# A pipelined attention block: value products for four columns in two slots of a step, transposes and projections in the other six

## The chip, the core and the metric

The kernel runs on one core of a Trainium2 chip. The metric is the time of one execution in device microseconds. The kernel is written for each engine by itself: TensorE (PE, with its weight loads PEld), VectorE (DVE), ScalarE (ACT), GpSimd (POOL) and SyncE (SP) each get a list of instructions that they work through in order, and semaphores are the only thing that holds one list back for another.

## The reference

```python
# x, ctx_1024: (8, 256, 256); 16 heads of 16 columns
x = x + jnp.tanh(g_xattn[0]) * _L0_xattn_ref(_layernorm(x), ctx_1024, ctx_1024, ...)
x = x + jnp.tanh(g_ffn[0]) * _L0_ffn_ref(_layernorm(x), ...)

def _L0_xattn_ref(query, key, value, Wq, bq, Wk, bk, Wv, bv, Wo, bo):
    q, k, v = proj(query, Wq, bq), proj(key, Wk, bk), proj(value, Wv, bv)
    scores = jnp.einsum('bhqd,bhkd->bhqk', q, k) / jnp.sqrt(jnp.float32(D_K))
    p_attn = jax.nn.softmax(scores, axis=-1)
    x = jnp.einsum('bhqk,bhkd->bhqd', p_attn, v)
    return x.transpose(0, 2, 1, 3).reshape(B, S, HEADS * D_K) @ Wo.T + bo

def _L0_ffn_ref(x, ...):
    gf = _global_net(x.mean(axis=1, keepdims=True), ...)
    out = x
    for _ in range(3):
        tf = _coupling_net(out, ...)      # 256 -> 256 -> 128 -> 64 -> 1
        out = out + (0.1 + adaptive_range * (0.7 * gf + 0.3 * tf - 0.5) * 2.0) * _twist(out)
    return out
```

## The kernel before

The eight batches go through a software pipeline of nine steps (`run_steps`). In step st five stages work on five batches: A transposes and projects batch st + 1 (queries, keys), B takes batch st - 1 through the products from which the row maxima are found, and projects its values, C takes batch st - 2 through scores, exp and the products with values, D (batch st - 3) divides by the sums, applies Wo and adds the residual, E (batch st - 4) transposes the state for the FFN. `a`, `b`, `c`, `d`, `e` in the code are the batches of these stages, `At(n)` is batch n by itself.

A step has eight slots j. In each slot TensorE first does `scores(b, c, j)`: eight matmuls on half-height tiles for two columns of b (into `s1_bank`, for max) and of c (into `st_bank`, for exp). After that come other pieces, each under an `if j == ...` in `step`: `times_value_pair` (products with values for two columns, 16 matmuls on 32-wide tiles into `pv_bank`), `transpose_outputs` of half 0 (its bank use is called o_a) and half 1 (o_b), `transpose_normed` (o_n), `transpose_context` (c_in), `transpose_x` (xn), `transpose_state` (x2n), `transpose_max`, `project_v`, `project_k`, `project_y`, `project_q`. Keys, values and Wo are multiplied in parts hi and lo, three products each. VectorE does in each slot the max of b (`max_of`), and between them the lo parts (`low_q`, `low_k`, `split_context` for ct_lo), the division (`norm_outputs` for o_n), the residual (`residual_sum`) and statistics. ScalarE does two exps a slot and copies banks out (`copy_...`, `split_...`).

What waits for what follows from the banks. Scores of a slot wait until exp and max of the slot before have read their banks. Three banks `misc[0..2]` are shared by all other pieces: the table `USES` lists, for each bank, who uses it in which order within a step, with the semaphore that says when the use is over, and `free_bank` waits for the use just before in that list:

```python
for back in range(1, 3 * len(order)):
    name, stage, signal, per, more = order[(i - back) % len(order)]
    at = Step(st.base + (i - back) // len(order)).batch(stage)
```

The probabilities that exp writes lie in four places; exp of column pair j waits for the products of column pair j - 4 (`pv_done`). From step 8 on the FFN's first products (`products`, four for each of three units in steps 8, 9 and the tail) run beside the last batches of attention: `split_hi` on ScalarE and `split_lo` on VectorE make their input from the transposed state. After step 9 (`LAST`) comes the tail with the FFN's layers, two batches a unit.

## Time and profile before

| | us |
|---|---|
| median of 3 runs (lowest, highest) | 261.99 (261.87, 262.78) |
| the profiled execution | 261.96 |
| its span | 260.2 |
| busy: PE, DVE, ACT, POOL | 239.6, 192.8, 168.6, 125.9 |
| of the span | 92%, 74%, 65%, 48% |

The span is the time between the first and the last instruction of the profiled execution; 1.76 us lie around it. Busy times are sums over the whole span. A step in the middle is about 19.5 us long, the nine steps take most of the first 190 us, and the tail the rest.

### The profile page before, as it was taken

What the parts mean: (1) busy time and instruction counts of PE and PEld (TensorE: products, weight loads), DVE (VectorE), ACT (ScalarE), POOL (GpSimd) and SP (SyncE); (2) the same over time, 40 slices, a digit from 0 to 9 for tenths busy, and PEclk for the clock granted to TensorE, in tenths of its full rate; (3) what the DMA queues carried; (4) which work ended last, traced back from release to release, by engine and by line L of the source; (5) the groups of instructions that cost most, each with busy time, mean ns of one, the idle gap of its engine ahead of it and who ended that gap; (6) DMA issues with size and microseconds to landing.
All of it is one profiled execution on the core that took longest, in us unless ns stands there. A gap on an engine that the chain in (4) does not pass through costs nothing.

```text
span 260.2 us, 5753 instructions
## 1 busy us (share of the span) xinstructions
PE 239.6 (92%) x1970; PEld 169.7 (65%) x1970; DVE 192.8 (74%) x478; ACT 168.6 (65%) x362; POOL 125.9 (48%) x194
## 2 busy tenths in 40 slices
PE   7789898999999999999998899999999898999970
PEld 7667665778678678678675567666675665566540
DVE  5589888689989989988986966821422439999876
ACT  2455476567667767767776767767684636765664
POOL 5999935903353343350250430093291799990012
PEclk9999999999999999999999999999999999999995
DMA  5974556254045044033033000000000000000044
GB/s 162 289 244 158 164 153 217 77 164 169 0 145 187 4 144 147 5 120 132 0 124 129 3 3 5 1 3 3 3 1 0 3 0 0 1 0 4 0 161 163
DMA packets 24726, 21.37 MB, mean 82 GB/s; under 512 B 3850, under 2 KB 24666, under 8 KB 24698
## 3 DMA queue, kind: packets, MB, share of 16 engines
q1 hardware_dynamic: 23126, 19.93, 23.4%
q10 hardware_dynamic: 1044, 0.93, 1.0%
q8 instruction: 16, 0.26, 0.4%
q0 software_dynamic: 528, 0.14, 0.4%
q14 instruction: 12, 0.10, 0.1%
HBM read 5.97 MB, written 2.10 MB: 31 GB/s over the span
## 4 chain that ended last, share of the span: by engine, by line
PE 67%; DVE 20%; ACT 4%; DVEq 3%; issue 3%; ACTq 1%; POOL 0%; POOLq 0%
PE bank L646 19%; PE bank L750 11%; PE bank L681 10%; PE bank L800 8%; PE bank L640 6%; PE bank L689 4%; DVE mixed L1607 4%; DVE neg_max L1379 3%; PE bank L777 3%; DVE x L1572 3%; PE bank L968 2%; PE bank L829 1%; DVE uv L1595 1%; PE bank L820 1%; DVEq L1604 1%
## 5 line engine op out<-in xcount | busy, mean ns | idle before, releaser
L1379 DVE TENSOR_REDUCE neg_max<-bank 128x2 f32<-128x512 f32 x128 | 82.0, 683 | 12.9 <-PE bank L681 12.6
L1175 ACT ACTIVATE probs<-bank 128x512 f32<-128x512 f32 x128 | 70.1, 604 | 19.0 <-PE bank L689 17.0
L681 PE MATMUL bank<-k_st,q_st 63*128 63x256 f32 x256 | 47.2, 309 | 3.3 <-ACT probs L1175 2.0
L689 PE MATMUL bank<-q_st,k_st 64*128 64x256 f32 x256 | 47.3, 311 | 0.0
L681 PEld LDWEIGHTS bank<-k_st,q_st 63*128 63x128 f32 x256 | 32.9, 185 | 17.8 <-issue 9.7
L513 POOL TENSOR_TENSOR var_eps<-mean_var_all,eps 128x2 f32<-128x2 f32 x8 | 1.6, 204 | 72.4 <-DVE mean_var_all L1422 72.4
L689 PEld LDWEIGHTS bank<-q_st,k_st 64*128 64x128 f32 x256 | 32.7, 185 | 2.5 <-issue 2.4
L750 PE MATMUL bank<-probs,v_sl 128*32 128x256 f32 x512 | 34.3, 385 | 0.0
L829 PE MATMUL bank<-v_sl,w_sb 128*128 128x512 f32 x48 | 23.6, 614 | 0.5 <-ACT v_sl L1077 0.5
L559 POOL TENSOR_SCALAR xr<-x,mean_var_all,rstd_all 128x256 f32<-128x256 f32 x16 | 22.4, 1405 | 0.0
L750 PEld LDWEIGHTS bank<-probs,v_sl 128*32 128x32 f32 x512 | 13.4, 109 | 10.0 <-ACT probs L1175 0.4
L528 POOL TENSOR_SCALAR xn<-x_in,mean_var,rstd 128x256 f32<-128x256 f32 x14 | 17.0, 1222 | 0.7
L550 POOL TENSOR_SCALAR x2n<-x,mean_var_all,rstd_all 128x256 f32<-128x256 f32 x14 | 17.0, 1224 | 0.7
L513 POOL TENSOR_TENSOR var_eps<-mean_var,eps 128x2 f32<-128x2 f32 x8 | 1.6, 194 | 32.6 <-DVE mean_var L1405 32.6
L564 POOL TENSOR_SCALAR tw<-xr 128x128 f32<-128x128 f32 x32 | 16.9, 550 | 0.7
L646 PE MATMUL bank<-x_t,wq_t 128*128 128x256 f32 x64 | 16.1, 392 | 0.9 <-ACT x_t L1112 0.9
L1084 ACT ACTIVATE probs<-bank,b_sb 128x512 f32<-128x512 f32 x12 | 8.2, 687 | 12.5 <-PE bank L829 12.5
L1077 ACT ACTIVATE v_sl<-bank,b_sb 128x512 f32<-128x512 f32 x24 | 15.2, 687 | 1.7 <-PE bank L820 1.5
L829 PEld LDWEIGHTS bank<-v_sl,w_sb 128*128 128x128 f32 x48 | 8.1, 189 | 9.9 <-issue 6.5
L646 PEld LDWEIGHTS bank<-x_t,wq_t 128*128 128x128 f32 x64 | 11.4, 189 | 3.3 <-DVE wq_t L1334 1.1
L1069 ACT ACTIVATE q_hi<-bank,bqk 128x256 fp32r<-128x256 f32 x16 | 6.8, 471 | 10.4 <-PE bank L646 8.6
L1317 DVE TENSOR_TENSOR ot_lo<-bank,ot_hi 128x512 fp32r<-128x512 f32 x8 | 5.4, 675 | 9.5 <-ACT ot_hi L1151 9.5
(203 smaller groups left out, 529.7 us busy)
## 6 DMA issues: line engine op xcount, KB each, us to landing
q_st<-q_hi SPq DMA_DIRECT2D x32, 128.0 KB, 2.1
k_st<-k_hi SPq DMA_DIRECT2D x30, 128.0 KB, 2.1
x_in<-in_x_dram SPq DMA_DIRECT2D x8, 256.0 KB, 3.1
c_in<-in_ctx_dram SPq DMA_DIRECT2D x8, 256.0 KB, 3.2
q_st<-q_lo SPq DMA_DIRECT2D x16, 128.0 KB, 2.2
k_st<-k_lo SPq DMA_DIRECT2D x16, 128.0 KB, 2.1
out_dram<-x SPq DMA_DIRECT2D x4, 256.0 KB, 2.2
out_dram<-x SPq DMA_DIRECT2D x7, 128.0 KB, 1.8
```

The costliest lines, as they stand in the source:

```text
L528: last = nc.gpsimd.tensor_scalar(xn[:, t, :], x_in[:, a.n(), t, :], mean_var[:, t, 0:1], rstd[:, t:t + 1], ALU.subtract, ALU.mult)
L550: last = nc.gpsimd.tensor_scalar(x2n[:, t, :], x2[:, d.n(), t, :], mean_all[:, d.n(), t:t + 1], rstd_all[:, d.n(), t:t + 1], ALU.subtract, ...
L559: last = nc.gpsimd.tensor_scalar(xr[:, b, t, :], x2[:, b, t, :], mean_all[:, b, t:t + 1], rstd_all[:, b, t:t + 1], ALU.subtract, ALU.mult)
L564: last = nc.gpsimd.tensor_scalar(tw[:, b, :, to * Q:(to + 1) * Q], xr[:, b, :, of * Q:(of + 1) * Q], factor, None, ALU.mult)
L646: last = nc.tensor.matmul(psum, lhs_t, rhs, start=(i == 0), stop=(i == len(pairs) - 1))
L681: return nc.tensor.matmul(psum[:, t * S:(t + 1) * S], q_st[b.ring][rows, j, t * P:(t + 1) * P], k_st[b.ring][rows, j, :], start=True, stop ...
L689: return nc.tensor.matmul(st_bank[e][:, i * S:(i + 1) * S], k_st[c.ring][rows, 2 * g + i, t * P:(t + 1) * P], q_st[c.ring][rows, 2 * g + i ...
L750: last = nc.tensor.matmul(pv_bank[SLOT * i:SLOT * (i + 1), g % 2 * S:(g % 2 + 1) * S], v_sl[:, c.u, t, 4 * g + i, :], probs[:, j % 4, 2 * ...
L800: last = nc.tensor.matmul(uv_psum(n)[:, :], x_part[p % 2][ci][:, k // TC, k % TC * P:(k % TC + 1) * P], w_part[:, ci, :], start=(i == 0), ...
L829: last = nc.tensor.matmul(l2_bank[:, :], w2_sb[:, ci, :], h1[n % 2][:, ci, :], start=(ci == 0), stop=(ci == C - 1))
L1175: nc.scalar.activation(probs[:, j % 4, 2 * e_row:2 * e_row + 2, :].rearrange("p i s -> p (i s)"), st_bank[e_row][:, :], ACT.Exp, scale=DK ...
L1379: nc.vector.tensor_reduce(neg_max[:, j // 4, i, j % 4, :], max_psum(b, j, i)[:, :].rearrange("p (t s) -> p t s", t=TC), AX.X, ALU.max, neg ...
```

## The change

The pieces of a step are dealt out anew. Products with values come for four columns at once, in slots 0 and 4; c_in's transposes go to slot 1 behind V, o_b's and the state's to slot 2, K to slot 3 behind o_n, Y stays in slot 5, o_a (now a step earlier, for c) and xn go to slot 6, Q stays in slot 7. The probabilities have eight places, so exp waits for a batch that is one step back. The memory for that comes from the FFN's buffers, which now lie over buffers of the projections. The uses of the three banks are dealt out anew too, with a list of their own for steps 1 and 2 and some waits written by hand (`TURNS`). VectorE and ScalarE get their pieces at other slots to match. The diff, cut to its core:

```diff
-        probs = sb("probs", [P, 4, 4, S])
+        probs = sb("probs", [P, 8, 4, S])
         o_t = sb("o_t", [P, 2, G, S])
         o_n = sb("o_n", [P, TC, D])
         x_b = sb("x_b", [P, TC, D])
...
@@ -254,44 +258,68 @@
 
 
 
-        USES = [
-            [("o_a", "D", o_normed, 2, 1), ("o_b", "D", o_normed, 2, 2), ("o_nt", "D", ot_lo_done, 1, 1), ("y", "D", x2_done, 1, 1)],
-            [("max1", "C", max_t_copied, 2, 2), ("v", "B", v_done, 1, 1), ("c_t", "A", ct_lo_done, 1, 1),
-             ("k", "A", k_lo_done, 2, 2), ("x2_t", "E", state_ready, 2, 2)],
+        FIRST_USES = [
+            [],
+            [("v", "B", v_done, 1, 1), ("c_t", "A", ct_lo_done, 1, 1), ("k", "A", k_lo_done, 2, 2)],
             [("x_t", "A", x_t_copied, 1, 1), ("max0", "B", max_t_copied, 2, 1), ("q", "A", q_lo_done, 2, 2)],
         ]
-
-        def bank_of(use):
-
-            return next(m for m in range(3) if any(u[0] == use for u in USES[m]))
+        USES = [
+            [("max1", "C", max_t_copied, 2, 2), ("o_b", "D", o_normed, 2, 2), ("o_nt", "D", ot_lo_done, 1, 1),
+             ("max0", "B", max_t_copied, 2, 1), ("o_a", "C", o_normed, 2, 1)],
+            [("c_t", "A", ct_lo_done, 1, 1), ("k", "A", k_lo_done, 2, 2), ("x_t", "A", x_t_copied, 1, 1)],
+            [("v", "B", v_done, 1, 1), ("x2_t", "E", state_ready, 2, 2), ("y", "D", x2_done, 1, 1), ("q", "A", q_lo_done, 2, 2)],
+        ]
+
+        TURNS = {(2, "c_t"): (k_lo_done, 2 * 3), (2, "v"): (q_lo_done, 2 * 3), (2, "max0"): (v_done, 2),
+                 (2, "q"): (max_t_copied, 3), (2, "o_a"): (wo_bv_added, 1), (TAIL, "x2_t"): (uv_done, TP), (TAIL, "y"): (ot_lo_done, B)}
+
+        def bank_for(use, at):
+
+            n = at.base
+            if use == "max1":
+                return pv_bank if n == 0 else misc[0]
+            if use == "max0":
+                return misc[2] if n < 2 else misc[0]
+            if use == "x_t":
+                return misc[2] if n < 3 else misc[1]
...
 
         def free_bank(pe, st, use):
 
-            m = bank_of(use)
-            order = USES[m]
+            turn = TURNS.get((st.base, use))
+            m, order = next((m, order) for m, order in enumerate(FIRST_USES if st.base < 2 else USES) if any(u[0] == use for u in order))
             i = [u[0] for u in order].index(use)
-            for back in range(1, 3 * len(order)):
+            if turn is not None:
+                pe.wait_ge(turn[0], turn[1])
+            for back in range(1, 3 * len(order) if turn is None else 0):
                 name, stage, signal, per, more = order[(i - back) % len(order)]
                 at = Step(st.base + (i - back) // len(order)).batch(stage)
-                if at is not None and at.base == 0 and name == "max1":
+                if at is None or name == "max1" and at.base == 0:
                     continue
...
@@ -312,7 +340,8 @@
             return part[:, w // 2, :, :].rearrange("p c n -> p (c n)")
 
         W_ORDER = (1, 0, 2, 3)
-        FIRST_PRODUCTS = (2, 3, 4, 7)
+        FIRST_PRODUCTS = (2, 3, 6, 7)
+        SECOND_PRODUCTS = (1, 2, 3, 5)
 
         SCALED_BY_ACT = ((2, 0), (2, 1), (5, 0), (5, 1), (4, 1), (6, 0), (6, 1), (7, 0), (7, 1))
         ON_POOL = (4, 0)
...
@@ -902,40 +928,43 @@
                 for j in range(8):
                     scores(b, c, j)
                     if j == 0 and d:
+                        times_value_pair(d, 4)
                         times_value_pair(d, 6)
-                    if j in (2, 4, 6) and c:
-                        times_value_pair(c, j - 2)
-                    if j == 0:
-                        if d:
-                            if d.base == 0:
-                                pe.wait_ge(wo_bv_added, 1)
-                            transpose_outputs(st, d, 0)
+                    if j == 4 and c:
+                        times_value_pair(c, 0)
+                        times_value_pair(c, 2)
+                    if j == 6 and st.base == LAST:
+                        times_value_pair(c, 4)
+                    if j == 1:
                         if c:
                             transpose_max(st, c, 1, "max1")
-                    if j == 1:
                         if b and st.base > 1:
                             project_v(st, b, 0)
                             project_v(st, b, 1)
+                        if a and st.base > 1:
+                            transpose_context(st, a)
+                    if j == 2:
                         if d:
                             transpose_outputs(st, d, 1)
-                    if j == 2 and st.base == LAST:
-                        transpose_state(st, e)
-                    if j == 2 and a and st.base > 1:
-                        transpose_context(st, a)
+                        if e:
+                            transpose_state(st, e)
                     if j == 3:
                         if d:
                             transpose_normed(st, d)
                         if a and st.base > 1:
-                            transpose_x(st, a)
-                    if j == 4:
+                            project_k(st, a)
+                    if j == 5:
                         if b and st.base > 1:
                             transpose_max(st, b, 0, "max0")
+                        if d:
+                            project_y(st, d)
+                        if st.base == 2:
+                            output_bias()
+                    if j == 6:
+                        if c:
+                            transpose_outputs(st, c, 0)
                         if a and st.base > 1:
-                            project_k(st, a)
-                    if j == 5 and d:
-                        project_y(st, d)
-                    if j == 6 and e and st.base < LAST:
-                        transpose_state(st, e)
+                            transpose_x(st, a)
                     if j == 7 and a and st.base > 1:
                         project_q(st, a)
                     if st.base == 1:
...
@@ -1169,47 +1194,46 @@
                     if c:
                         for i in range(2):
                             act.wait_ge(st_ready, c.count(16, 2 * j + i + 1))
-                            if i == 0 and (c.base > 0 or j >= 4):
-                                act.wait_ge(pv_done, c.count(8, j - 3))
+                            if i == 0 and c.base > 0:
+                                act.wait_ge(pv_done, c.count(8, j - 7))
                             e_row = 1 - i
-                            nc.scalar.activation(probs[:, j % 4, 2 * e_row:2 * e_row + 2, :].rearrange("p i s -> p (i s)"),
+                            nc.scalar.activation(probs[:, j, 2 * e_row:2 * e_row + 2, :].rearrange("p i s -> p (i s)"),
                                                  st_bank[e_row][:, :], ACT.Exp, scale=DK ** -0.5).then_inc(exp_done, 1)
                     if j == 0:
                         if d:
                             copy_outputs(d, 1)
+                    if j == 1:
                         if c:
                             copy_max(c, 1, "max1")
-                    if j == 1:
                         if b and st.base > 1:
                             copy_values(b)
-                    if j == 2 and st.base == LAST:
-                        copy_state(e, misc[bank_of("x2_t")])
                     if j == 2 and a and st.base > 1:
                         copy_context(a)
                     if j == 3:
                         if d:
                             copy_normed(d)
                         if a and st.base > 1:
-                            copy_x_t(a)
+                            split_k(a)
                     if j == 4:
+                        if e:
+                            copy_state(e, bank_for("x2_t", e))
                         if c:
                             copy_outputs(c, 0)
-                        if b and st.base > 1:
-                            copy_max(b, 0, "max0")
-                        if a and st.base > 1:
-                            split_k(a)
-                    if j == 7:
-                        if e and st.base < LAST:
-                            copy_state(e, misc[bank_of("x2_t")])
-                        if a and st.base > 1:
-                            split_q(a)
+                    if j == 5 and b and st.base > 1:
+                        copy_max(b, 0, "max0")
+                    if j == 6 and a and st.base > 1:
+                        copy_x_t(a)
+                    if j == 7 and a and st.base > 1:
+                        split_q(a)
...
@@ -1484,18 +1509,20 @@
                     if st.base == 2 and j == 0:
                         dve.wait_ge(k_lo_done, 4)
                         low_k(At(2))
-                    if st.base == 2 and j == 6:
+                    if st.base == 2 and j == 4:
                         output_weight_lo()
-                    if j == 1 and 1 < st.base < B:
-                        if st.base == 2:
-                            dve.wait_ge(q_lo_done, 4)
+                    if st.base == 2 and j == 5:
+                        add_output_bias()
+                    if j == 1 and st.base == 2:
+                        dve.wait_ge(q_lo_done, 4)
                         low_q(At(st.base))
-                    if j == 2 and d:
-                        norm_outputs(d, 1)
-                    if j == 4 and 1 < st.base and st.base + 2 < B:
+                    if j == 1 and 1 < st.base and st.base + 2 < B:
                         input_statistics(At(st.base + 2))
-                    if j == 3 and a and st.base > 1:
-                        split_context(a)
+                    if j == 2:
+                        if d:
+                            norm_outputs(d, 1)
+                        if a and st.base > 1:
+                            split_context(a)
                     if j == 4 and d:
                         split_normed(d)
                     if j == 5 and a and st.base > 1:
@@ -1504,12 +1531,13 @@
                         residual_sum(d)
                     if j == 7 and d:
                         output_statistics(d)
+                    if j == 7 and c:
+                        norm_outputs(c, 0)
                     if st.base == 2 and j == 7:
                         prepare_signs()
-                    if 3 <= st.base <= 6 and j == 5:
-                        split_w1(2 * (st.base - 3))
-                        split_w1(2 * (st.base - 3) + 1)
-                    if st.base == B and j == 1:
+                    if 3 <= st.base <= 6 and j in (1, 3):
+                        split_w1(2 * (st.base - 3) + j // 2)
+                    if st.base == B and j == 0:
                         split_lo(0)
                     if st.base == B and j == 5:
                         split_lo(1)
```

How it moves instructions is seen best in three places.

TensorE, slot 1 of step 2, before: the values of batch 1 (`wkv`, `ct`), between two slots' scores (`k_st`, `q_st`):

```order
L689 MATMUL bank<-q_st_49,k_st_52 128x256
L646 MATMUL bank<-wkv_hi,ct_hi 128x256 [waits k_lo_done]
L646 MATMUL bank<-wkv_hi,ct_hi 128x256
L646 MATMUL bank<-wkv_lo,ct_hi 128x256 x2
L646 MATMUL bank<-wkv_hi,ct_lo 128x256 x2
L646 MATMUL bank<-wkv_hi,ct_hi 128x256 x2
L646 MATMUL bank<-wkv_lo,ct_hi 128x256 x2
L646 MATMUL bank<-wkv_hi,ct_lo 128x256 x2
L681 MATMUL bank<-k_st_53,q_st_50 128x256 [waits exp_done,s1_maxed]
```

After:

```order
L794 MATMUL bank<-ident,max_parts 32x128 [waits max_parts_done]
L675 MATMUL bank<-wkv_hi,ct_hi 128x256 [waits q_lo_done]
L675 MATMUL bank<-wkv_hi,ct_hi 128x256
L675 MATMUL bank<-wkv_lo,ct_hi 128x256 x2
L675 MATMUL bank<-wkv_hi,ct_lo 128x256 x2
L675 MATMUL bank<-wkv_hi,ct_hi 128x256 x2
L675 MATMUL bank<-wkv_lo,ct_hi 128x256 x2
L675 MATMUL bank<-wkv_hi,ct_lo 128x256 x2
L669 MATMUL bank<-ident,c_in 128x128 [waits k_lo_done,c_loaded1]
L669 MATMUL bank<-ident,c_in 128x128 x3
L710 MATMUL bank<-k_st_53,q_st_50 128x256 [waits exp_done,s1_maxed]
```

The first product of V waited for k_lo and now waits for q_lo; max's transposes stand ahead of it and c_in's behind it.

VectorE, slots 1 to 4 of a middle step (step 4), before; `neg_max` are the maxima, `max_parts` their parts for the transposes:

```order
L1379 TENSOR_REDUCE neg_max<-bank 128x2 [waits s1_ready] x2
L1434 RECIPROCAL rden<-bank 128x16 [waits o_tp_ready]
L1438 TENSOR_TENSOR o_n<-bank,rden 128x2x128 [waits rden_done]
L1379 TENSOR_REDUCE neg_max<-bank 128x2 [waits s1_ready] x2
L1317 TENSOR_TENSOR ct_lo<-bank,ct_hi 128x512 [waits ct_hi_done]
L1390 CAST max_parts<-neg_max 128x16 [waits s1_maxed,max_tp_ready]
L1392 TENSOR_TENSOR max_parts<-neg_max,max_parts 128x16
L1379 TENSOR_REDUCE neg_max<-bank 128x2 [waits s1_ready] x2
```

After:

```order
L1404 TENSOR_REDUCE neg_max<-bank 128x2 [waits s1_ready] x2
L1459 RECIPROCAL rden<-bank 128x16 [waits o_tp_ready]
L1463 TENSOR_TENSOR o_n<-bank,rden 128x2x128 [waits rden_done]
L1339 TENSOR_TENSOR ct_lo<-bank,ct_hi 128x512 [waits ct_hi_done]
L1404 TENSOR_REDUCE neg_max<-bank 128x2 [waits s1_ready] x2
L1394 TENSOR_SCALAR uv_hi<-w_sb,sign 128x256
L1415 CAST max_parts<-neg_max 128x16 [waits s1_maxed,max_tp_ready]
L1417 TENSOR_TENSOR max_parts<-neg_max,max_parts 128x16
L1404 TENSOR_REDUCE neg_max<-bank 128x2 [waits s1_ready] x2
```

ct_lo moved from behind the maxima of slot 3 to behind o_n in slot 2, and a piece of the FFN's weights (`uv_hi`) stands behind the maxima of slot 3.

ScalarE, slots 4 to 6 of step 9, before; `probs` are exps, `q_hi` the third FFN unit's input:

```order
L1147 COPY o_t<-bank 128x512 [waits pv_done]
L1062 COPY o_t<-bank 128x512 [waits uv_ready]
L1175 ACTIVATE probs<-bank 128x512 [waits pv_done,st_ready]
L1175 ACTIVATE probs<-bank 128x512 [waits st_ready]
L1058 CAST q_hi<-x_in 128x512 [waits uv_ready,state_ready]
L1058 CAST q_hi<-x_in 128x512
L1175 ACTIVATE probs<-bank 128x512 [waits pv_done,st_ready]
L1175 ACTIVATE probs<-bank 128x512 [waits st_ready]
```

After:

```order
L1172 COPY o_t<-bank 128x512 [waits pv_done]
L1200 ACTIVATE probs<-bank 128x512 [waits pv_done,st_ready]
L1200 ACTIVATE probs<-bank 128x512 [waits st_ready]
L1087 COPY o_t<-bank 128x512 [waits uv_ready]
L1083 CAST q_hi<-x_in 128x512 [waits uv_ready,state_ready]
L1083 CAST q_hi<-x_in 128x512
L1200 ACTIVATE probs<-bank 128x512 [waits pv_done,st_ready]
L1200 ACTIVATE probs<-bank 128x512 [waits st_ready]
```

The copy of the second unit's last product (`o_t` waiting for `uv_ready`) stood ahead of slot 5's exps and now stands behind them, directly ahead of the casts to `q_hi`.

## Rows read from the trace of the kernel before

**Rows 1.** Page, part 1: busy us, share of the span, instructions.

```profile
PE 239.6 (92%) x1970; PEld 169.7 (65%) x1970; DVE 192.8 (74%) x478; ACT 168.6 (65%) x362; POOL 125.9 (48%) x194
```

**Rows 2.** Windows, step 5: length, busy PE, PEld, DVE, ACT, POOL, granted clock, DMA.

```profile
89.60:109.18 19.58, 19.58 (x204) 14.52 (x206) 17.72 (x41) 14.17 (x33) 7.97 (x10) 1.00 0.30 98
```

**Rows 3.** Timeline of TensorE, step 5: start, us, engine, line, operation, count.

```profile
91.92 0.50 PE L646 MATMUL bank<-wkv_hi,ct_hi 128*128 128x256 f32 x2
...
93.97 0.38 PE L681 MATMUL bank<-k_st,q_st 63*128 63x256 f32 x1
...
94.65 1.07 PE L750 MATMUL bank<-probs,v_sl 128*32 128x256 f32 x16
...
94.89 0.83 PE L750 MATMUL bank<-probs,v_sl 128*32 128x256 f32 x12
...
95.65 0.66 PE L640 MATMUL bank<-ident,c_in 128*128 128x128 f32 x4
96.23 0.38 PE L681 MATMUL bank<-k_st,q_st 63*128 63x256 f32 x1
...
96.91 0.66 PE L640 MATMUL bank<-ident,o_n 128*128 128x128 f32 x4
...
97.93 0.38 PE L681 MATMUL bank<-k_st,q_st 63*128 63x256 f32 x1
...
99.28 0.40 PE L750 MATMUL bank<-probs,v_sl 128*32 128x256 f32 x4
99.61 0.28 PE L767 MATMUL bank<-ident,max_parts 128*32 128x128 f32 x1
99.65 0.48 PE L646 MATMUL bank<-ct_hi,wkv_hi 128*128 128x256 f32 x2
...
101.26 0.39 PE L681 MATMUL bank<-k_st,q_st 63*128 63x256 f32 x1
```

**Rows 4.** Timeline of VectorE, step 5.

```profile
94.51 1.29 DVE L1379 TENSOR_REDUCE neg_max<-bank 128x2 f32<-128x512 f32 x2 [0.56 <-PE bank L681]
...
95.99 0.42 DVE L1438 TENSOR_TENSOR o_n<-bank,rden 128x256 f32<-128x256 f32 x1
...
97.97 0.68 DVE L1317 TENSOR_TENSOR ct_lo<-bank,ct_hi 128x512 fp32r<-128x512 f32 x1
98.57 0.17 DVE L1390 CAST max_parts<-neg_max 128x16 fp32r<-128x16 f32 x1
...
105.95 0.73 DVE L1411 SCALAR_TENSOR_TENSOR x<-bank,tanh_g,x_b 128x512 f32<-128x512 f32 x1
```

**Rows 5.** Timelines of VectorE and TensorE, step 7, slot 3.

```profile
135.06 0.42 DVE L1438 TENSOR_TENSOR o_n<-bank,rden 128x256 f32<-128x256 f32 x1
...
135.63 0.63 PE L640 MATMUL bank<-ident,o_n 128*128 128x128 f32 x4 [0.19 <-DVE o_n L1438]
```

**Rows 6.** Timelines of TensorE and VectorE, step 2.

```profile
32.76 0.51 PE L646 MATMUL bank<-wkv_hi,ct_hi 128*128 128x256 f32 x2
...
49.54 0.38 PE L681 MATMUL bank<-k_st,q_st 63*128 63x256 f32 x1
...
33.81 0.87 DVE L1427 SCALAR_TENSOR_TENSOR q_lo<-bank,bqk,q_hi 128x256 fp32r<-128x256 f32 x2
```

**Rows 7.** Timeline of TensorE, step 8, the first FFN product.

```profile
153.11 0.73 PE L800 MATMUL bank<-uv_hi,q_hi 128*128 128x512 f32 x2 [0.42 <-DVE q_lo L1445]
```

**Rows 8.** Timeline of TensorE, step 9, second transposes of values.

```profile
170.47 0.63 PE L777 MATMUL bank<-ident,o_t 128*128 128x128 f32 x4 [0.36 <-DVE o_n L1438]
```

**Rows 9.** Timeline of ScalarE and weight loading, step 9, third unit.

```profile
182.85 1.15 ACT L1058 CAST q_hi<-x_in 128x512 fp32r<-128x512 f32 x2
...
184.86 0.30 PEld L800 LDWEIGHTS bank<-uv_hi,q_hi 128*128 128x128 f32 x2 [0.51 <-DVE q_lo L1445]
```

**Rows 10.** Timeline of TensorE, the tail's start.

```profile
189.47 0.66 PE L777 MATMUL bank<-ident,o_t 128*128 128x128 f32 x4
```

103 lines of the change are left out of this document (53 added, 50 removed).

## The prediction

> **What bounds the kernel now.** I read the page's busy times first: TensorE 92% of the span, VectorE 74% [rows 1]. A share over the whole span hides stages, so I cut the trace at the steps of the software pipeline. In step 5 (89.60 to 109.18) TensorE is busy for all of the 19.58 us, at a granted clock of 1.00, VectorE for 17.72 [rows 2]. So a middle step lasts as long as the list of TensorE's instructions, and a wait put into that list costs its full length. Then TensorE's timeline, from start to start, because the printed durations overlap: a slot's scores take 0.68 (93.97 to 94.65), a pair of value products 1.00 (94.65 to 95.65), four transposes 0.58 (95.65 to 96.23), eight in a row 1.02 (96.91 to 97.93), K 1.61 (99.65 to 101.26), V with four transposes behind it 2.05 (91.92 to 93.97) [rows 3]. A pair is four groups of four matmuls: a group inside takes 0.24 (94.65 to 94.89), the last, with the next operation in another tile shape, 0.33 (99.28 to 99.61) [rows 3].
>
> **The removed switches.** Let a switch of kind cost the 0.09 between those two groups. Two pairs side by side then cost not 2.00 but 2.00 less 0.09 to 0.13: I take 1.88, with 2.00 as the bound if the seam saves nothing. This happens in slots 0 and 4: 0.24 a step. Transposes: before, three blocks stood alone (o_a, c_in, x2n: 3 x 0.58), one behind V (2.05 less a product's 1.61: 0.44), o_n and xn together (1.02): 3.20. Now c_in stands behind V (0.44), two blocks of eight (2 x 1.02) and o_n ahead of K (0.51, a half of a block of eight): 2.99. That is 0.21 less. Max's small transposes move from a pair to a full-array product in slot 1, worth 0.05 at most. Together a middle step's list gets 0.5 shorter (bounds 0.3 and 0.7).
>
> The Trainium skill (TensorEngine Tiling (Array Packing), section Key Properties) says that a change of tiling mode, not of tile alone, drains TensorE. The trace agrees in sign: the group ahead of such a change takes 0.09 longer [rows 3]. By that rule alone a step with fewer changes can only be shorter; what follows speaks against that.
>
> **The new waits of a middle step.** Slot 3: the transposes of o_n follow the scores, as before, but slot 2 has shrunk from 2.26 (93.97 to 96.23) to 0.68 + 1.02 = 1.70. VectorE's part has not: its max starts 0.54 after the slot, o_n ends at 96.41 (95.99 + 0.42), 2.44 after the slot's start at 93.97 [rows 3, 4]. Add 0.15 from an end on VectorE to TensorE's start: step 7 shows it (o_n ends 135.48, transposes at 135.63 [rows 5]). TensorE could start 1.70 + 0.68 = 2.38 after slot 2's start and gets its data at 2.59: a stall of 0.21. K stands right behind in the same slot and needs ct_lo, now VectorE's next instruction (0.60 to the one behind it; 97.97 to 98.57 [rows 4]): ready at 2.44 + 0.60 + 0.15 = 3.19, wanted at 2.59 + 0.51 = 3.10, 0.09 more. Slot 7: Q now takes the bank that y leaves when the residual sum is done. Slot 6 has become 1.70 too; VectorE there does max (0.54 + 1.20) and the sum (0.73, at 105.95 [rows 4]), free for TensorE at 0.54 + 1.20 + 0.73 + 0.15 = 2.62, wanted at 1.70 + 0.68 = 2.38: 0.24. The copy of x_t comes out at about 2.55 and hides behind it. Slot 1: V waits for q_lo; about 0.05. Behind all of these stand the next scores, and behind those exp and max, so nothing on TensorE can pass. Sum 0.59 against 0.5: **+0.1 for each of steps 5 and 6**. Bounds: without any wait -0.5, with both ends against it +0.4.
>
> The eight places for probabilities give exp an earlier release. Before, no wait of TensorE's in step 5 came from there [rows 2], so I cost that at nothing; the cover is TensorE's own full list.
>
> **Step 2.** The values of batch 1 move to the bank where the queries of batch 2 lie until q_lo is done, and the order shows that wait. Before, V started at 32.76; VectorE reached q_lo at 33.81 and was done with it at 34.68 [rows 6]. With 0.15, V starts at 34.83: +2.07. Nothing behind makes room: slot 2 of this step holds scores alone, K then waits for ct_lo behind the late transposes of c_in, the transposes of o_a for the output bias. It has a pair less (-1.0), the small slots eat that. I walk it through slot by slot and reach step 3 at 51.7 instead of 49.54. **+2.1**, bounds 1.7 and 2.5. If all of it were absorbed it would be 0.
>
> **Steps 3 and 4.** Step 3 has no state to transpose, so its slot 2 is 1.26 by the list; with two exps between slots it can't be under about 1.57, and o_n is late by 0.35: **+0.2** after the savings. Step 4 has the +0.1 and the FFN's constants on VectorE ahead of max at its start (0.4 of VectorE's time, just there where q_lo now holds V): **+0.35**.
>
> **Steps 7 to 9 and the tail.** Step 7 had its wait for o_n already (0.26: it would have started at 135.37, 0.67 after its scores) [rows 5], and lacks K and Q; the saving stays, **-0.6**. Step 8: the first FFN product at 153.11 has waited 0.42 for its split input [rows 7]; the split is done a step earlier now, so -0.42 and the 0.5 of saving, against 0.1 of waits: **-0.8**. Step 9: a pair moves in from the next step's start (+0.87), o_a from the tail (+0.41), transposes in longer blocks (-0.49), joins (-0.27): +0.52 of TensorE. Old waits go: that for o_n ahead of 170.47 [rows 8], 0.36 by its row, which I count as 0.43 since the scores ahead end earlier, and some 0.1 of the 0.51 of idle weight loading ahead of 184.86 [rows 9]. A new one comes: ScalarE splits the third unit's input (1.15 at 182.85, then VectorE's 1.30, then products at 184.86: 2.01 [rows 9]) only behind the copy of products that now stand in slot 5; by this chain the products come 0.77 late. Together **+0.7**. Tail: the four transposes of o_a at 189.47 leave [rows 10], half a block of eight: **-0.5**.
>
> **Sum:** 2.1 + 0.2 + 0.35 + 0.2 - 0.6 - 0.8 + 0.7 - 0.5 = +1.65. The profiled execution took 261.96, the median of the runs is 261.99, so no correction: **263.6 us**.
>
> **Rivals.** (1) The waits in slots 3 and 7 don't form, because VectorE and ScalarE, with less between slots, run ahead: steps 3 to 6 then win their 0.5 to 0.7 and the sum falls by 0.7 x 4 to 260.8. For it: VectorE has 1.9 us free in a step [rows 2]. Against it: the chain scores, max, o_n has a fixed length from the slot's start [rows 3, 4], and step 7 shows exactly this wait [rows 5]. This is what the skill's rule of the drain comes to if it rules alone. (2) The late V of step 2 is absorbed, since step 2 is not full: 261.5. For it: step 2 has waits for exp of its own. Against: everything behind V is in TensorE's order. (3) Both: 258.7; this is the other side, and decides as soon as steps 3 to 6 are under 19.2. (4) The reverse: VectorE becomes the bound at the seam of two steps, where residual sum, two maxes, statistics, o_n of half 0, the parts of max and q_lo now follow one another between slot 6 and slot 1. By the rows these take some 9.2 of 10.2 us; if they exceed it, max holds back scores by 0.35 a step in four steps: 265.0.
>
> **From cases to numbers.** Forecast 0.44, own range 262.7 to 264.7; (1) 0.22, (2) 0.14, (3) 0.08, (4) 0.12. A measurement here tells 0.5% from no change, that is 260.7 and 263.3. Faster: (3) and half of (1) and a little of (2), 0.21. Same: the other half of (1), most of (2), and the lower third of the forecast, 0.35. Slower: the rest, 0.44. Range for 8 in 10: from just under rival 1 (260.2) to over rival 4 (265.5); what lies outside is most of (3) and the tails.
>
> **What the profile after would show.** Right: V of step 2 waits for q_lo and starts near 34.8; step 3 begins near 51.7; middle steps of 19.5 to 19.7 with TensorE's waits on o_n in slot 3 (0.2 to 0.3) and on the residual sum in slot 7 (0.2 to 0.3); two pairs side by side 1.85 to 1.9; third unit's products late by 0.7 in step 9. Wrong: middle steps at 19.0 (rival 1), step 3 at 49.6 (rival 2), or waits for max in slots 0 and 1 (rival 4). The whole forecast rests most on step 2: without it the sum is below no change.

## The result, and the profile after

The changed kernel took 266.11 us (median of 4, 265.14 to 267.53) against 262.25 for the kernel before (median of 4): a ratio of 1.015, 95% interval 1.0123 to 1.0177. It is 1.5% slower, 3.9 us; forecast was 263.6, range 260.2 to 265.5. The profiled execution is the slowest of the four, 267.53 us with a span of 265.7.

From the page of the changed kernel: part 1, and from part 2 TensorE's granted clock in 40 slices, in tenths of full speed.

```profile
PE 240.7 (91%) x1970; PEld 173.6 (65%) x1970; DVE 192.0 (72%) x478; ACT 167.5 (63%) x362; POOL 127.3 (48%) x194
...
PEclk9999977999999999999999889999999999999996
```

TensorE's busy time is 240.7 against 239.6 [rows 1], although the changed list is meant to be shorter by half a microsecond in every middle step. The clock line shows why the sum doesn't fall: two places with sevens and eights in the middle of the run. The mean granted clock of the profiled execution was 0.971, before 0.990. The same line of the kernel before:

```profile
PEclk9999999999999999999999999999999999999995
```

I took the start of each step (its first scores) from TensorE's timeline. This table gives the steps' lengths, the kernels of the experiments too:

| kernel | 2 | 3 | 4 | 5 | 6 | 7 | 8 |
|---|---|---|---|---|---|---|---|
| before | 19.45 | 19.84 | 19.50 | 19.55 | 19.49 | 17.75 | 21.79 |
| forecast for the change | +2.1 | +0.2 | +0.35 | +0.1 | +0.1 | -0.6 | -0.8 |
| changed | 24.36 | 20.01 | 19.87 | 19.44 | 19.43 | 16.94 | 22.20 |
| e1 transposes in V's wait | 22.85 | 20.18 | 19.87 | 19.44 | 19.44 | 16.95 | 22.22 |
| e2 other bank for V | 19.90 | 20.20 | 19.86 | 19.45 | 19.43 | 16.94 | 22.21 |
| e3 transposes in step 7 | 23.26 | 20.20 | 19.86 | 19.44 | 19.41 | 16.94 | 20.91 |
| e4 o_b, context swapped | 22.23 | 20.37 | 19.71 | 19.40 | 19.25 | 17.05 | 22.02 |
| e5 e2, Q's bank | 20.03 | 19.83 | 19.56 | 19.23 | 19.19 | 16.94 | 22.28 |
| e6 e2, transposes in step 7 | 19.90 | 20.01 | 19.87 | 19.43 | 19.42 | 16.94 | 20.93 |
| e7 e2, single pairs | 19.67 | 20.96 | 20.39 | 19.99 | 20.00 | 17.25 | 22.37 |
| e8 all mends | 20.03 | 19.25 | 19.35 | 19.05 | 19.03 | 16.94 | 20.89 |
| e9 before, V waits | 22.92 | 19.87 | 19.50 | 19.55 | 19.50 | 17.80 | 21.76 |
| e10 e8, step 9 | 20.03 | 19.23 | 19.36 | 19.03 | 19.03 | 16.95 | 20.87 |
| e11 e10, transposes in step 2 | 20.02 | 19.25 | 19.34 | 19.03 | 19.03 | 16.94 | 20.89 |

The loss is step 2 with 4.91 (forecast 2.1) and step 8 with 0.41 (forecast -0.8). Step 2's start was 0.49 later too; over the profiles of all these kernels it lies between 30.09 and 30.71, in the old order as well (30.71 in e9), so this is not the change's. Step 9 and the tail together came out at +0.22, forecast +0.2.

Windows of the changed kernel over step 2 (length, busy of PE, PEld, DVE, ACT, POOL, granted clock, DMA share, GB/s):

```profile
30.00:34.00 4.00, 2.52 (x23) 1.73 (x21) 3.38 (x9) 3.03 (x7) 3.68 (x8) 1.00 0.50 151
34.00:38.70 4.70, 3.48 (x16) 3.38 (x16) 2.07 (x7) 0.51 (x1) 2.25 (x5) 0.64 0.38 88
38.70:41.90 3.20, 1.94 (x19) 1.30 (x18) 2.23 (x4) 2.62 (x6) 0.00 (x0) 1.00 1.03 345
41.90:45.40 3.50, 3.50 (x20) 3.25 (x20) 1.41 (x5) 0.86 (x4) 0.00 (x0) 0.51 0.49 162
```

And TensorE's timeline there; a bracket gives the idle time ahead of a row and what ended it:

```profile
35.22 0.80 PE L675 MATMUL bank<-wkv_hi,ct_hi 128*128 128x256 f32 x2 [1.86 <-DVE q_lo L1452]
35.82 0.63 PE L675 MATMUL bank<-wkv_lo,ct_hi 128*128 128x256 f32 x2
36.24 0.63 PE L675 MATMUL bank<-wkv_hi,ct_lo 128*128 128x256 f32 x2
...
37.95 0.91 PE L669 MATMUL bank<-ident,c_in 128*128 128x128 f32 x4
38.79 0.38 PE L710 MATMUL bank<-k_st,q_st 63*128 63x256 f32 x1
...
40.10 0.35 PE L710 MATMUL bank<-k_st,q_st 63*128 63x256 f32 x1 [0.57 <-DVE neg_max L1404]
...
41.79 0.59 PE L675 MATMUL bank<-ct_hi,wkv_hi 128*128 128x256 f32 x2 [0.62 <-DVE ct_lo L1339]
42.18 0.63 PE L675 MATMUL bank<-ct_hi,wkv_lo 128*128 128x256 f32 x2
42.61 0.63 PE L675 MATMUL bank<-ct_lo,wkv_hi 128*128 128x256 f32 x2
```

V is where the forecast put it, behind q_lo, with a wait of 1.86 us: it starts 4.64 after the step, before 2.67, so 1.97 later (forecast 2.07). But its twelve products and four transposes then take from 35.22 to 38.79: 3.57, where they take 2.05 in [rows 3]. A row of two V products is followed by the next after 0.42 to 0.43, in a middle step after 0.24. The granted clock of the window around it is 0.64: TensorE ran at half speed, 1.2 instead of 2.4 GHz, from 35.16 to 38.57. In what follows this is called a fall of the clock, and the time at half speed a half-speed stretch. K, after two short waits (0.57 ahead of the scores, 0.62 for ct_lo), again runs with 0.43 for two products, at a granted clock of 0.51 (half speed from 41.99 to 45.40). In the kernel before the clock stayed at 1.00 from the first step to the tail.

Step 8 begins in the same way. Windows over slots 6 and 7 of step 7 and what follows:

```profile
146.80:149.00 2.20, 1.36 (x13) 0.97 (x13) 1.63 (x3) 0.73 (x2) 0.00 (x0) 1.00 0.54 186
149.00:150.60 1.60, 0.99 (x8) 0.64 (x9) 1.57 (x4) 1.40 (x4) 0.00 (x0) 1.00 0.00 1
150.60:154.90 4.30, 4.27 (x40) 2.06 (x40) 4.12 (x12) 2.06 (x5) 3.02 (x4) 0.60 0.02 4
```

```profile
149.02 0.35 PE L710 MATMUL bank<-k_st,q_st 63*128 63x256 f32 x1 [0.86 <-ACT probs L1200]
...
150.63 0.35 PE L710 MATMUL bank<-k_st,q_st 63*128 63x256 f32 x1 [0.62 <-DVE neg_max L1404]
...
151.60 3.40 PE L779 MATMUL bank<-probs,v_sl 128*32 128x256 f32 x32
```

(The second view is TensorE's timeline.) Slots 6 and 7 hold only 1.36 us of work in 2.20 and 0.99 in 1.60, one behind the other. The two pairs at step 8's start then take 3.40, and the granted clock is 0.60. Before, a slot with a pair and four transposes, busy throughout (2.50 of 2.50 us), stood between the two thin slots of this step (2.57 of 3.30 and 0.76 of 1.50).

A middle step is as it was worked out. Windows of steps 5 and 6, and the two waits of step 5 in TensorE's timeline:

```profile
94.82:114.26 19.44, 19.07 (x200) 14.64 (x199) 17.70 (x41) 14.14 (x32) 8.17 (x10) 1.00 0.29 98
114.26:133.69 19.43, 19.06 (x199) 14.63 (x198) 16.92 (x37) 14.15 (x32) 4.92 (x6) 1.00 0.25 86
```

```profile
102.72 0.63 PE L669 MATMUL bank<-ident,o_n 128*128 128x128 f32 x4 [0.17 <-DVE o_n L1463]
...
112.36 1.97 PE L675 MATMUL bank<-x_t,wq_t 128*128 128x256 f32 x8 [0.20 <-DVE x L1436]
```

TensorE, which was busy for all of step 5 [rows 2], now has 0.37 idle, in these two places: o_n in slot 3 and the residual sum (`x`) in slot 7. The new waits cost a little less than the new order saves: 19.44 against 19.55.

### The profile page after: what moved, and what is told of

Read it like the earlier page. It is cut to its first block, busy times and chain, and to the rows that moved or that the text cites. A ratio compares the mean times of both kernels' runs of the same rounds, so it can differ in the third digit from the quotient of the medians.

```text
span 265.7 us, 5749 instructions
## 1 busy us (share of the span) xinstructions
PE 240.7 (91%) x1970; PEld 173.6 (65%) x1970; DVE 192.0 (72%) x478; ACT 167.5 (63%) x362; POOL 127.3 (48%) x194
## 4 chain that ended last, share of the span: by engine, by line
PE 58%; DVE 26%; ACT 4%; DVEq 4%; issue 4%; DMA 1%; ACTq 1%
PE bank L675 19%; PE bank L779 10%; PE bank L710 8%; PE bank L826 8%; DVE neg_max L1404 7%; DVE mixed L1634 4%; PE bank L669 4%; PE bank L718 3%; DVE x L1599 2%; DMA x<-in_L_xattn_Wq_dram 1%; PE bank L855 1%; DVE x L1436 1%; DVE q_lo L1452 1%; DVE uv L1622 1%; PE bank L804 1%
## 5 line engine op out<-in xcount | busy, mean ns | idle before, releaser
L779 PE MATMUL bank<-probs,v_sl 128*32 128x256 f32 x512 | 32.6, 396 | 0.0
L779 PEld LDWEIGHTS bank<-probs,v_sl 128*32 128x32 f32 x512 | 15.3, 113 | 11.6 <-issue 1.5
L579 POOL TENSOR_SCALAR x2n<-x,mean_var_all,rstd_all 128x256 f32<-128x256 f32 x14 | 17.8, 1280 | 0.7
L1172 ACT COPY o_t<-bank 128x512 f32<-128x512 f32 x16 | 9.4, 587 | 10.0 <-PE bank L779 9.9
L1094 ACT ACTIVATE k_hi<-bank,bqk 128x256 fp32r<-128x256 f32 x16 | 6.8, 471 | 9.3 <-PE bank L675 9.3
```

The source lines that it names most:

```text
L579: last = nc.gpsimd.tensor_scalar(x2n[:, t, :], x2[:, d.n(), t, :], mean_all[:, d.n(), t:t + 1], rstd_all[:, d.n(), t:t + 1], ALU.subtract, ...
L779: last = nc.tensor.matmul(pv_bank[SLOT * i:SLOT * (i + 1), g % 2 * S:(g % 2 + 1) * S], v_sl[:, c.u, t, 4 * g + i, :], probs[:, j, 2 * (i % ...
```

## The experiments

Ratios are to the kernel before, on the same chip.

**e1_fill_wait.** Does the clock or the wait make step 2 long?

```diff
                     if j == 1:
+                        if st.base == 2:
+                            for _ in range(14):
+                                nc.tensor.transpose(pv_bank[:, 0:P], ident[:, :], ident[:, :])
                         if c:
                             transpose_max(st, c, 1, "max1")
```

> The changed kernel with 14 transposes of the identity into an unused bank in slot 1 of step 2, ahead of max's transposes, so that TensorE works while V waits for q_lo; nothing is computed from them. Theory A (the wait of 1.86 us lets the granted clock fall to half, and the half-speed stretches of 3.41 us each are the larger part of step 2's 4.9 us): V starts no earlier, but the clock stays at 1.0, V with four transposes takes 2.05 instead of 3.5, and step 2 is 21.5 to 22.2 us instead of 24.36; the kernel about 2.5 us faster than the changed one (263.5). Theory B (the waits alone do it): step 2 stays at 24 or more and nothing is won.

265.70 us (6 executions), ratio 1.0119 (1.0096 to 1.0143). Windows over step 2:

```profile
30.00:34.00 4.00, 3.16 (x31) 2.56 (x30) 3.42 (x8) 2.90 (x6) 3.68 (x7) 1.00 0.56 148
34.00:38.00 4.00, 3.50 (x31) 2.85 (x29) 2.25 (x8) 1.22 (x3) 1.99 (x5) 1.00 0.25 65
38.00:40.90 2.90, 1.85 (x15) 1.50 (x16) 2.56 (x5) 2.18 (x5) 0.00 (x0) 1.00 0.86 291
40.90:44.40 3.50, 3.50 (x27) 2.58 (x30) 1.92 (x6) 1.84 (x4) 0.00 (x0) 0.51 0.45 155
```

V still starts behind q_lo, but now the clock around it is 1.00 and slot 1 lasts 5.14 instead of 6.63: 1.49 of step 2 is V at half speed. The fall came later instead, in the window from 40.90, on K, which waits 0.62 for ct_lo in these short slots. So the forecast of 21.5 to 22.2 was half met (22.85), and the gain in the whole, 0.4 in the medians, is not clear of the changed kernel's interval. That V ran at full speed with its wait filled (0.29 us of it were left) shows that the idle wait halved its speed; why K fell here and not in e2, behind the same short waits, is not shown.

**e2_v_bank.** The wait itself taken away.

```diff
             if use == "v":
-                return misc[1] if n == 0 else misc[2]
+                return misc[1] if n < 2 else misc[2]
...
-        TURNS = {(2, "c_t"): (k_lo_done, 2 * 3), (2, "v"): (q_lo_done, 2 * 3), (2, "max0"): (v_done, 2),
+        TURNS = {(2, "c_t"): (q_lo_done, 2 * 3), (2, "v"): (k_lo_done, 2 * 3), (2, "max0"): (ct_lo_done, 4), (2, "k"): (v_done, 2),
```

> The changed kernel with V of batch 1 in the bank of the keys (it waits for k_lo, as before the change) and the transposes of batch 3's context in the bank of the queries behind it. Theory A (V's wait for q_lo is where step 2 goes wrong, first by its length, then by the clock that falls behind it): V starts near 33.3, no fall of the clock in step 2, step 2 at 19.6 to 20.4 us instead of 24.36, the kernel near 262.0. Theory C (step 2 is too thin in the new order, so that the clock falls or another wait comes in any case): step 2 stays above 22, the kernel above 264.

262.92 us (12 executions), ratio 1.0019 (0.9999 to 1.0039). TensorE in step 2:

```profile
33.35 0.50 PE L675 MATMUL bank<-wkv_hi,ct_hi 128*128 128x256 f32 x2
...
35.42 0.63 PE L669 MATMUL bank<-ident,c_in 128*128 128x128 f32 x4 [0.37 <-DVE q_lo L1452]
...
37.29 0.35 PE L710 MATMUL bank<-k_st,q_st 63*128 63x256 f32 x1 [0.57 <-DVE neg_max L1404]
...
38.89 0.51 PE L675 MATMUL bank<-ct_hi,wkv_hi 128*128 128x256 f32 x2 [0.53 <-DVE ct_lo L1339]
```

And windows over it:

```profile
30.00:34.00 4.00, 3.16 (x29) 2.49 (x28) 3.39 (x9) 3.02 (x7) 3.68 (x8) 1.00 0.50 150
34.00:38.00 4.00, 2.99 (x27) 2.27 (x27) 3.47 (x9) 2.06 (x6) 2.36 (x5) 1.00 0.27 39
38.00:41.00 3.00, 2.47 (x24) 2.13 (x24) 2.24 (x5) 1.48 (x5) 0.00 (x0) 1.00 1.06 356
```

V starts at 33.35 without a wait; the transposes of the context wait 0.37 for q_lo in its place. Step 2 is 19.90. The short waits for maxima (0.57) and ct_lo (0.53) are nearly as they were, and the clock stays at 1.00 through step 2. So the thin order does not make the clock fall in any case (theory C), and V's wait starts the first fall (theory A). The other profiles bear this out: those with the idle wait (changed, e3, e4, e9) all have a half-speed stretch in step 2, those without the wait (e2, e5 to e8, e10, e11) have none. Of the executions that were not profiled, only the mean clock is known. The twelve executions say what one half-speed stretch costs: the two with a mean granted clock of 0.990 took 261.35 and 261.59, the eight at 0.982 to 0.984 took 262.02 to 263.37, the two at 0.977 took 264.11 and 264.24. The middles of these groups lie 1.4 and 1.3 us apart: that is about 1.3 us each time the clock falls. The stretch that is left in the profile is that of step 8.

**e3_fill_thin.** The thin slots of step 7 filled.

```diff
+                    if st.base == B - 1 and j >= 6:
+                        for _ in range(6 if j == 6 else 5):
+                            nc.tensor.transpose(misc[1][:, 0:P], ident[:, :], ident[:, :])
                     if j == 7 and a and st.base > 1:
                         project_q(st, a)
```

> The changed kernel with six and five transposes of the identity into an unused bank in slots 6 and 7 of step 7, where TensorE idles; nothing is computed from them. Theory A (two thin slots one behind the other let the clock fall, and step 8 begins at half speed): slot 0 of step 8 takes 2.55 instead of 4.31 us and the kernel is 1.7 us faster than the changed one (264.4). Theory B (step 8's slot 0 is long for its two pairs and a wait, not for the clock): no gain, or a loss up to 0.5 by the transposes.

265.98 us (4), ratio 1.014 (1.0121 to 1.0158). In the profiled execution slot 0 of step 8 fell from 4.31 to 2.69 and step 8 from 22.20 to 20.91, near the 2.55 that was expected for the slot. The median doesn't show it: the gain of 1.7 that was expected is not there. The falls of step 2 are still in and differ from one execution to the next (mean granted clock 0.971 to 0.980; step 2, the same program as in the changed kernel, took 23.26 here and 24.36 there), so four executions can't tell 1.3 us. e6 repeats it without them.

**e4_slot3.** The order that should free slot 3, on the changed kernel.

```diff
                     if j == 1:
...
-                        if a and st.base > 1:
-                            transpose_context(st, a)
-                    if j == 2:
                         if d:
                             transpose_outputs(st, d, 1)
+                    if j == 2:
+                        if a and st.base > 1:
+                            transpose_context(st, a)
```

and on VectorE `norm_outputs(d, 1)` ahead of `max_of(b, 2)`.

> The changed kernel with o_b's transposes in slot 1 and the context's in slot 2 (swapped), and the division for o_n ahead of the maxima of slot 2 on VectorE, so that o_n and ct_lo are there before slot 3. If the waits for o_n and ct_lo make slot 3 3.10 us long: slot 3 at 2.80, middle steps at 19.1 instead of 19.43, the kernel 1.2 us faster than the changed one (264.9). If they only hide another wait (maxima late by 0.3 hold back the scores of slot 3): middle steps unchanged within 0.1.

266.36 us (5), ratio 1.0169 (1.0148 to 1.0189): nothing won. Slot 3 fell to 3.05 in step 5 and 2.91 in step 6 instead of 2.80. VectorE in step 5:

```profile
96.68 0.74 DVE L1425 BATCH_NORM_STATS2 stats<-x_in 128x6 f32<-128x256 f32 x2
...
97.66 0.45 DVE L1397 SCALAR_TENSOR_TENSOR uv_lo<-w_sb,ones,uv_hi 128x256 fp32r<-128x256 f32 x1
...
98.32 0.42 DVE L1463 TENSOR_TENSOR o_n<-bank,rden 128x256 f32<-128x256 f32 x1
98.66 1.28 DVE L1404 TENSOR_REDUCE neg_max<-bank 128x2 f32<-128x512 f32 x2
```

Ahead of slot 2's maxima stand now the statistics, a part of the FFN's weights (`uv_lo`) and the division; the maxima start at 98.66, 0.97 after the slot's scores at 97.69, and the second half of slot 3's scores waits for them: these scores take 1.04 (99.39 to 100.43) instead of 0.68. The wait for o_n became one for maxima. Step 5 (19.40) is the second branch of what was expected, step 6 (19.25) lies between the two. Step 9 lost besides: o_b's transposes in slot 1 wait 1.25 us for the copy of the maxima, as the row shows:

```profile
174.39 0.63 PE L804 MATMUL bank<-ident,o_t 128*128 128x128 f32 x4 [1.25 <-ACT max_t L1163]
```

**e5_slot7.** On e2: Q in x_t's bank.

```diff
-            [("c_t", "A", ct_lo_done, 1, 1), ("k", "A", k_lo_done, 2, 2), ("x_t", "A", x_t_copied, 1, 1)],
+            [("c_t", "A", ct_lo_done, 1, 1), ("k", "A", k_lo_done, 2, 2), ("x_t", "A", x_t_copied, 1, 1), ("q", "A", q_lo_done, 2, 2)],
...
                     if j == 6:
-                        if c:
-                            transpose_outputs(st, c, 0)
                         if a and st.base > 1:
                             transpose_x(st, a)
+                        if c:
+                            transpose_outputs(st, c, 0)
```

(The diff is cut: Q also leaves the third bank's list, and V of step 3 and the FFN's first products get the waits that follow from this.)

> The kernel of e2_v_bank with Q in the bank that x_t leaves (instead of the one that y leaves) and xn's transposes ahead of o_a's in slot 6. If Q's wait for the residual sum makes slot 7 0.24 us longer: slot 7 at 2.60 instead of 2.84, steps 3 to 6 a quarter of a us shorter each, step 4's wait of V for q_lo gone too, the kernel 1.0 to 1.4 us faster than e2_v_bank (261.6). If only the name of the wait changes (the copy of x_t comes just behind): under 0.4 us.

261.97 us (12), ratio 0.9992 (0.9974 to 1.0011), 0.95 under e2, a little less than the first branch. Slot 7 fell from 2.83 to 2.60, and slot 1 of step 3 from 3.45 to 3.00, since V no longer waits for q_lo there; slot 2 took 0.32 of that back (1.36, now 1.68), since the scores behind it now wait 0.35 for exp. In step 4 slot 1 kept 3.12: now its scores take 1.03 (72.93 to 73.96) instead of 0.68, since they wait for the maxima, which the FFN's constants make late. TensorE's waits from step 3 to step 6:

```profile
PE bank L669 <- DVE o_n L1463: 0.7, 4, 0.2
PE bank L710 <- ACT probs L1200: 0.4, 1, 0.4
```

The residual sum is gone from the list; o_n stays.

**e6_v_fill.** e2 with e3's transposes.

> The kernel of e2_v_bank with the eleven transposes of the identity in slots 6 and 7 of step 7 (nothing is computed from them). Theory A (every half-speed stretch of 3.41 us costs 1.3 us or so, and e2_v_bank has one in most of its runs, at the start of step 8): no such stretch ahead of the end, the kernel at 261.4, as the fastest runs of e2_v_bank are. Theory B (the stretch belongs to step 8's own work): it stays, 262.9.

261.83 us (12), ratio 0.999 (0.9975 to 1.0006), 1.1 under e2. Windows over slots 6 and 7 of step 7 and the start of step 8:

```profile
142.50:144.60 2.10, 1.90 (x20) 1.56 (x21) 1.74 (x3) 0.85 (x2) 0.00 (x0) 1.00 0.48 164
144.60:146.20 1.60, 1.60 (x15) 1.14 (x15) 1.57 (x4) 1.40 (x4) 0.00 (x0) 1.00 0.00 0
146.20:150.00 3.80, 3.80 (x51) 2.31 (x52) 3.62 (x12) 2.99 (x7) 2.63 (x4) 1.00 0.02 4
```

The clock holds where it was 0.60, with 1.90 of work in 2.10 and 1.60 in 1.60. Ten of twelve executions are at 261.25 to 262.09 with a mean clock of 0.990 to 0.993; two still fell once (263.19, 263.36). With V's wait and the thin slots both away, the changed order is worth nothing that can be measured against the kernel before; its middle steps of 19.43 are 0.1 shorter.

**e7_unpair.** What is pairing worth?

```diff
                     if j == 0 and d:
-                        times_value_pair(d, 4)
                         times_value_pair(d, 6)
-                    if j == 4 and c:
-                        times_value_pair(c, 0)
-                        times_value_pair(c, 2)
-                    if j == 6 and st.base == LAST:
-                        times_value_pair(c, 4)
+                    if j in (2, 4, 6) and c:
+                        times_value_pair(c, j - 2)
```

> The kernel of e2_v_bank with the products with values one pair at a time again, in slots 0, 2, 4 and 6; all else as changed. If the forecast's account is right (two pairs side by side save 0.12 to 0.13 each, but short slots 2 and 6 let the waits for o_n and for the residual sum out, 0.5 a step): middle steps at 19.2 to 19.3 instead of 19.44, so undoing the heart of the change wins 0.1 to 0.2 a step. If pairing pays beyond the seam: middle steps at 19.6 or more.

265.85 us (4), ratio 1.0142 (1.0128 to 1.0155): 2.9 slower than e2 in the medians, and 4.3 slower than e2's two executions without a fall, since no execution of e7 shows one (mean clock 0.988 to 0.993). Middle steps took 20.0: the second branch, pairing pays beyond the seam. Slot by slot (e2, then e7): 2.54, 2.77, 1.69, 3.10, 2.53, 2.29, 1.69, 2.83 and 1.67, 3.17, 2.69, 2.73, 1.67, 2.70, 2.70, 2.67. A second pair costs 0.86 in slots 0 and 4 and 1.00 alone in slots 2 and 6, so a seam saves 0.14, close to the forecast's 0.12. The waits in slots 3 and 7 went as expected (-0.37, -0.16). But slots 1 and 5 got 0.40 longer each. VectorE in slot 0 and 1 of step 5:

```profile
91.50 0.16 DVE L1411 CAST max_parts<-neg_max 128x16 fp32r<-128x16 f32 x1
...
91.83 1.28 DVE L1400 TENSOR_REDUCE neg_max<-bank 128x2 f32<-128x512 f32 x2
93.03 0.87 DVE L1448 SCALAR_TENSOR_TENSOR q_lo<-bank,bqk,q_hi 128x256 fp32r<-128x256 f32 x2
93.82 1.28 DVE L1400 TENSOR_REDUCE neg_max<-bank 128x2 f32<-128x512 f32 x2
```

In slot 0 VectorE has extra pieces beside the maxima (the parts of max, and q_lo behind): from 91.50 to 93.90 it needs 2.4 us, and with one pair the slot is 1.67. V then starts at 93.95, at q_lo's end. In slot 5 it is not VectorE's ot_lo, as one might expect: Y starts at 104.23, 0.37 behind its end, but 0.14 behind ScalarE's copy of the state (it ends at 104.09), whose bank Y takes by the lists. So the long slots of the change stand where the other engines have extra pieces; in this order that is worth 0.8 a step (slots 1 and 5), more than the two seams (0.28).

**e8_all.** All mends: e2, e5, the transposes in step 7, and e4's swap only in steps that have a projection, with statistics and FFN weights moved to slots 3 to 5:

```diff
-                    if j == 1 and 1 < st.base and st.base + 2 < B:
+                    if j == (1 if st.base == 2 else 3) and 1 < st.base and st.base + 2 < B:
                         input_statistics(At(st.base + 2))
...
-                    if 3 <= st.base <= 6 and j in (1, 3):
-                        split_w1(2 * (st.base - 3) + j // 2)
+                    if 3 <= st.base <= 6 and j in (4, 5):
+                        split_w1(2 * (st.base - 3) + j - 4)
```

> All mends in one: e2's bank for V, Q in x_t's bank with xn ahead of o_a, o_b in slot 1 and the context's transposes in slot 2 for steps with a projection, o_n's division ahead of slot 2's maxima with the statistics and the FFN's weights moved to slots 3 to 5, and the transposes of the identity in step 7. If the waits in slots 3 and 7 and the fall of the clock are all that eats the savings: middle steps at 18.9, no half-speed stretch ahead of the end, the kernel at 259.5 to 260.5, faster than before. If VectorE takes over as the bound (scores waiting for maxima): middle steps above 19.2, 261 or more.

260.83 us (7), ratio 0.9939 (0.9918 to 0.996). Windows of steps 5 and 6:

```profile
88.46:107.51 19.05, 19.05 (x199) 14.73 (x198) 17.57 (x42) 14.10 (x32) 8.08 (x10) 1.00 0.30 100
107.51:126.54 19.03, 19.03 (x199) 14.71 (x198) 16.91 (x38) 14.10 (x32) 4.72 (x6) 1.00 0.26 87
```

19.05 and 19.03 with TensorE busy throughout: between the two branches, slot 3 at 2.90 instead of 2.80. Four of seven executions still had one fall of the clock (mean 0.982 to 0.984, 260.83 to 261.31), so the median missed the 259.5 to 260.5; the others took 259.30 to 259.95. Where these falls lie is not shown, since the profiled execution (259.30) has none.

**e9_before_wait.** The wait alone, in the old order.

```diff
+                        if b and st.base == 2:
+                            pe.wait_ge(q_lo_done, 2 * 3)
                         if b and st.base > 1:
                             project_v(st, b, 0)
```

> The kernel before the change with one wait more: V in step 2 waits for q_lo, as the changed kernel's does; its order and banks are those of before. Theory A (the wait by itself costs its length, and again through the clock that falls behind it, in the old order too): V some 1.9 us later, step 2 at 21.3 to 24 us instead of 19.45, a half-speed stretch in step 2 in most runs, the kernel 2 to 4.5 us slower than before. Theory C (the old order, fuller in step 2, absorbs it and keeps the clock): under 1 us.

267.13 us (5), ratio 1.0167 (1.0142 to 1.0191): this line alone makes the old kernel as slow as the change did. Windows over step 2, and V in the timeline:

```profile
31.00:35.30 4.30, 1.65 (x17) 0.99 (x15) 4.05 (x8) 2.82 (x7) 3.98 (x9) 1.00 0.44 118
35.30:36.90 1.60, 1.55 (x12) 1.47 (x12) 0.00 (x0) 0.00 (x0) 0.10 (x1) 1.00 0.31 55
36.90:40.40 3.50, 3.50 (x29) 1.95 (x28) 1.29 (x2) 1.67 (x3) 0.00 (x0) 0.51 0.89 298
```

```profile
35.35 0.50 PE L646 MATMUL bank<-wkv_hi,ct_hi 128*128 128x256 f32 x2 [2.08 <-DVE q_lo L1429]
```

V's wait is 2.08; V starts 1.97 later in its step than before; step 2 takes 22.92, 3.47 more, and in the third window, 1.5 us after V's start, the clock is 0.51. The profiled execution had one fall; three of the five had a lower mean clock still (0.977) and took 267.13 to 267.56. Theory A holds in the old order too, with a loss of 4.8 in the medians, a little over its 2 to 4.5; theory C falls.

**e10_step9.** On e8:

```diff
-        SECOND_PRODUCTS = (1, 2, 3, 5)
+        SECOND_PRODUCTS = (1, 2, 3, 4)
```

> The kernel of e8_all with the second unit's last product in slot 4 of step 9 instead of slot 5, so that its copy no longer stands between slot 5's exps and the split of the third unit's input on ScalarE. If that copy makes the third unit's products 0.77 us late: step 9 and its last slots 0.6 to 0.8 us shorter, the kernel 0.7 faster than e8_all. If the split waits for the state or the exps anyway: no difference.

259.23 us (5), ratio 0.9878 (0.9858 to 0.9899), 1.6 under e8, part of it fewer falls of the clock (one of five executions, by its mean of 0.985). Step 9 up to the start of its last slot fell from 19.53 to 18.95. ScalarE in step 9:

```profile
178.42 0.59 ACT L1094 COPY o_t<-bank 128x512 f32<-128x512 f32 x1 [0.98 <-PE bank L826]
...
179.87 1.15 ACT L1090 CAST q_hi<-x_in 128x512 fp32r<-128x512 f32 x2
```

The casts to q_hi start at 179.87, 15.06 after the step's first scores (164.81), with the copy of the products (`o_t`, 178.42) out of their way; in e8 it was 15.94 (180.63, step from 164.69). In e8 TensorE's products of the third unit waited for this chain:

```profile
182.64 0.73 PE L826 MATMUL bank<-uv_hi,q_hi 128*128 128x512 f32 x2 [0.50 <-DVE q_lo L1477]
```

This wait is gone in e10, the products start 0.56 earlier in the step. The forecast had 0.77 for it.

**e11_fill_step2.** On e10:

```diff
+                    if st.base == 2 and j in (0, 3):
+                        if j == 3:
+                            pe.wait_ge(max_t_copied, 2)
+                        for _ in range(6 if j == 0 else 4):
+                            nc.tensor.transpose(pv_bank[:, 0:P], ident[:, :], ident[:, :])
```

> The kernel of e10_step9 with ten transposes of the identity in slots 0 and 3 of step 2, where TensorE idles 0.8 and 0.5 us; nothing is computed from them. Theory A (some runs of e8_all, those near 261.0, still have one half-speed stretch, from the thin slots of step 2): no run with such a stretch, the kernel 0.5 us faster in the median than e10_step9. If the stretch lies elsewhere: no difference.

258.92 us (4; 258.70 to 259.00), ratio 0.9865 (0.985 to 0.988), the lowest median of all kernels here. No execution shows a fall (mean clock 0.989 to 0.991). In the median it is 0.3 under e10, which its five executions (258.43 to 260.21) don't separate; what the added transposes do to the clock of step 2 is therefore not shown.

## Why the prediction was wrong, step by step

**Step 2, the step that failed.** "Before, V started at 32.76 [...] With 0.15, V starts at 34.83: +2.07. Nothing behind makes room [...] +2.1, bounds 1.7 and 2.5": the wait was there and was sized well (V 1.97 later). What failed is the cost of the work behind the wait: the sum went on with durations from rows at a granted clock of 1.00 and put a fall of the clock at nothing, without a reason. Step 2 lost 4.91. By e1 and e2, of the 4.46 between the changed kernel and e2, 1.49 is V at half speed (slot 1: 6.63, 5.14 in e1), 1.12 and 0.43 are K and the next scores at half speed (slots 3 and 4: 4.35 and 2.96, in e2 3.23 and 2.53), together 3.04, and 1.42 is the wait (slot 1 in e1 5.14, in e2 3.72). Without the clock step 2 would have lost 1.87. No bound and no rival held this case. These sizes are those of one execution, the slowest of four.

**Step 8** missed for the same reason: -0.8 forecast, +0.41 measured, and -0.86 in e6, where the clock holds. The thin slots of step 7 had been weighed by their length, not by what follows them.

Both take together 3.04 + 1.27 = 4.3 us of the 5.6 that the profiled execution lost. The rest is 1.3, and 0.5 of it is the later start of step 2: without the clock the change cost 0.8, half of the forecast's 1.65. In the medians the loss is 3.9; by their mean granted clocks (0.970 to 0.978) the four executions have two or three falls each.

The Trainium skill says (TensorE: Matmul & The Clock Gate, section HAM oscillation — how this bites in real kernels) that in a loop with a wait for a DMA ahead of each burst of matmuls the clock is throttled again in the wait and every burst starts slow. The traces agree in kind, for waits on VectorE and ScalarE: a clock of 0.64 behind V's wait, 0.51 in e9, 0.60 behind step 7's thin slots, and 1.00 at V in e2 and at step 8's start in e6. Not every wait does it: e2's waits of 0.84, 0.37, 0.57 and 0.53 in step 2 leave the clock at 1.00.

**The middle steps** were right in their waits and missed a little in the savings. In slot 3 of step 5 o_n's transposes start 0.90 after the slot's scores (forecast 0.89), K 0.60 behind them (0.60), the next scores 1.60 behind K (1.61); slot 7 was to be 0.24 longer and is (2.84, 2.60 in e5); two pairs cost 1.86 after 0.68 of scores. Steps 5 and 6 got 0.1 shorter instead of 0.1 longer: a seam saves 0.14, not 0.12, and max's small transposes save 0.16, not 0.05 at most (0.20 behind o_a before, from 91.05 to the next scores at 91.25; 0.04 ahead of V now, 98.03 to 98.07). Step 4 hit (+0.37), by the cause that was named: V behind a late q_lo makes slot 1 3.20 instead of 2.74. Step 3 hit (+0.17) by luck: its slot 2 took 1.32, less than the 1.57 that it was said to need, and its slot 1 3.35 instead of 3.08, as V waits for q_lo there too (3.00 in e5), which the forecast had not counted. "I cost that at nothing" of the eight places is not tested: e7 kept them.

**Step 7** won 0.81 (forecast 0.6), **step 9 and tail** lost 0.22 (0.2). The new wait behind the copy in step 9 was there, at 0.56 instead of 0.77 (e10).

**Rivals.** Rival 1, waits that don't form, is refuted by the rows of slots 3 and 7; rival 2, step 2 absorbing V's wait, by e9 and the changed kernel; rival 3, both together, falls with either; rival 4, VectorE as the bound, didn't come about in steps 5 and 6 of the change, but scores that wait for maxima came up in e4, and V behind q_lo in e7, once slots are cut differently.

## What to carry to other kernels

When a wait of a microsecond or two is put into TensorE's full list, price the work behind it at half speed as well as the wait: here 1.9 us of wait cost 4.5 in step 2, and 2.1 in the old order 3.5. Look for neighbouring slots that a new order makes thin, not only at each slot's length; a bank chosen so that V does not wait won 3.2 us (e2), and transposes of no use in two idle slots 1.1 more (e6); in e1, e3 and e11 such transposes won nothing that is clear of the noise. And where TensorE's pieces are dealt out anew, put the long slots where another engine has extra pieces: in this order that was worth more (0.8 a step) than the saved changes of tile shape (0.28).

## What the runs showed of the hardware

- Behind a wait of 1.86 us the granted clock fell to half (0.50 from 35.16 to 38.57), and two of V's products took 0.43 us instead of 0.24. The same kernel without this wait (e2) shows 1.00 throughout step 2.
- The same program falls a different number of times from one execution to the next: e2's twelve took 261.35 to 264.24, in groups about 1.3 us apart that go with their mean granted clock (0.990, 0.983, 0.977). A median of few executions of such a kernel can move by a microsecond by itself; the kernel before, with mean clocks of 0.987 to 0.993, stays within 261.66 to 262.83 in the fifty executions beside the experiments.
